# A four-layer transformer, mixture-of-experts and Mamba kernel: scan steps spread over more of the turn, and the second lane's tail moved into the experts

## What was changed

- The slots are no longer seven for each pair of heads. `SLOTS` gives the eight pairs 7, 6, 5, 4, 5, 4, 5 and 5 of them, `PLACES` tells where in the pair they stand, and six more (41 to 46) stand in the transition. Lane B's preparation is two slots shorter, and the scans stand in slots 13 to 44: 5 in pair 2, 4 in pair 3, 5 in pair 4, 4 in pair 5, 5 in each of the pairs 6 and 7, and 4 in the transition.
- Lane B's output projection, its turn back and its layer norms, which stood in pair 7 and in the transition, stand in the experts' steps 1 to 14. Its router and first small expert, which stood in the transition, follow in step 14, and `B0`, at which the small experts' steps begin, goes from 3 to 12.
- The gate z is copied out of bank 7 and its SiLU is taken later in one instruction. Bank 7 is no longer used by lane A's first projection, so two waits go; a few more are set differently, and tiles are placed apart that now live at the same time.
- At the start of a turn, `scores(0, 1)` comes ahead of the last four `values`, on banks 4 and 5 alone.
- The first third of the gate's low weights is loaded after the last weighing of the values, and only the last third waits for the scan to be done.

The diff, cut to its core:

```diff
@@ -199,6 +201,7 @@
         e2, gate2 = piece(NT, lane="B"), piece(NT, lane="B")
         pr2 = piece(NT, E2, lane="B")
         pT2 = piece(S, dt=F32R, lane="B")
+        again("B", SCANNED)
         su = piece(2, S, lane="B")
         hid_b = piece(NHID - 8, S, lane="B")
         NB_A = (NJ - NHID) % NHID
...
@@ -373,12 +376,15 @@
                 return PER_A[name] * self.turn if name in PER_A else PER_B[name] * (self.turn - 1)
 
         NU = NI * DS
-        PER = 7
-        XP = 6
-        DECAY, SCAN, READ, SUM = XP + 8, XP + 9, XP + 10, XP + 11
-        SUMMED = SUM + NU - 1
+        SLOTS = (7, 6, 5, 4, 5, 4, 5, 5)
+        PLACES = {7: (0, 1, 2, 3, 4, 5, 6), 6: (0, 1, 3, 4, 5, 6), 5: (0, 1, 3, 4, 6), 4: (0, 2, 4, 6), 3: (1, 3, 5)}
+        START = [sum(SLOTS[:p]) for p in range(NP + 1)]
+        XP = 5
+        DECAY, SCAN, READ, SUM = XP + 7, XP + 8, XP + 9, XP + 10
+        END = SUM + NU
+        BY, BX = 11, 12
         TURN, LW, LD = 10, 11, 12
-        B0 = 3
+        B0 = 12
         NEXT = 28
         WCH = 11
 
...
@@ -388,10 +394,10 @@
 
 
         def rope_bank(n):
-            return bk[(7, 0, 1, 2, 6, 5, 6, 4)[n] if n < 8 else (5, 6, 5, 5)[n % 4]]
+            return bk[(3, 0, 1, 2, 6, 4, 6, 5)[n] if n < 8 else (5, 6, 5, 5)[n % 4]]
 
         def value_bank(i):
-            return bk[(4, 5, 3, 4, 5, 4, 5, 4)[i]]
+            return bk[4 + i % 2]
 
         def value_part(i):
             return divmod((0, 2, 4, 6, 1, 3, 5, 7)[i], 2)
...
@@ -487,9 +499,11 @@
                     for p in range(NP):
                         if A and p + 3 < NP:
                             load_wqk(p + 3)
-                        for k in range(PER * p, PER * p + PER):
+                        for k in range(START[p], START[p + 1]):
                             slot(k)
                     if not A:
+                        for k in range(START[NP], END):
+                            slot(k)
                         store_out()
                         break
                     sp.wait_ge(sem["proj_made"], since("proj_made") + 4 * NP)
...
@@ -498,12 +512,14 @@
                         wait_stored(sp, NQK + 3)
                     load_wu(0)
                     sp.wait_ge(sem["pv_made"], since("pv_made") + NP)
+                    load_wg(0)
+                    for k in range(START[NP], END):
+                        slot(k)
                     sp.wait_ge(sem["wo_made"], since("wo_made") + NP)
-                    if B:
-                        sp.wait_ge(sem["hc_done"], since("hc_done") + NU)
                     for c in range(NJ // WCH):
                         w = slice(c * WCH * P, (c + 1) * WCH * P)
-                        sp.dma_start(wg_l[:, w].bitcast(F32), wg_low[:, w]).then_inc(sem["wg_low_in"], 16)
+                        if c:
+                            load_wg(c)
                         sp.wait_ge(sem["wg_low_in"], since("wg_low_in") + 16 * (c + 1))
                         sp.dma_start(wd[:, c * WCH:(c + 1) * WCH, :].rearrange(flat), wd_in[:, w]).then_inc(sem["wd_in_"], 16)
                         sp.wait_ge(sem["wd_in_"], since("wd_in_") + 16 * (c + 1))
...
@@ -557,8 +573,6 @@
 
                     if L is laneB and k == 0:
                         pe.wait_ge(sem["y_copied_a"], since("y_copied_a"))
-                        if A:
-                            pe.wait_ge(sem["rope_terms"], since("rope_terms") + 1)
                     else:
                         pe.wait_ge(sem["y_copied_" + L.name], since("y_copied_" + L.name) + k)
                     for t in range(NT):
...
@@ -577,7 +591,7 @@
                     if 1 <= i <= NI:
                         pe.wait_ge(sem["xin_done"], since("xin_done") + i)
                     elif i > NI:
-                        pe.wait_ge(sem["sz_done"], since("sz_done") + i - NI)
+                        pe.wait_ge(sem["z_kept"], since("z_kept") + i - NI)
                     c = slice(i * P, (i + 1) * P)
                     mm3(bk[7][:, :], win_h[:, c], win_l[:, c], laneB.xT_h[:, :], laneB.xT_l[:, :])\
                         .then_inc(sem["xz_made"], 1)
...
@@ -607,16 +621,12 @@
                 def slot(k):
                     if not B:
                         return
-                    if k in (1, 2, 4, 5):
-                        xz((1, 2, 4, 5).index(k))
+                    if k < 2 * NI:
+                        xz(k)
                     if k == XP:
                         xproj()
                     if k == XP + 2:
                         spread_dt()
-                    if k == SUMMED + 1:
-                        out_proj()
-                    if k == SUMMED + 3:
-                        turn_y(laneB, 1)
                     if 0 <= k - SUM < NU:
                         sum_states(k - SUM)
 
...
@@ -642,11 +652,9 @@
 
                 def up2(j):
                     c = slice(j * P, (j + 1) * P)
-                    if j == 0:
-                        wait_xT(laneB, 1)
-                    else:
+                    if j:
                         pe.wait_ge(sem["relu_done"], since("relu_done") + j)
-                    if j == 1 and A:
+                    elif A:
                         pe.wait_ge(sem["combT_done"], since("combT_done") + 1)
                     mm3(bk[3][:, :], w1_h[:, c], w1_l[:, c], laneB.xT_h[:, :], laneB.xT_l[:, :]).then_inc(sem["up2_made"], 1)
                     if j:
...
@@ -665,6 +673,9 @@
                 def step_b(t):
                     if not B:
                         return
+                    if t == 2:
+                        logits2()
+                        up2(0)
                     if t == 6:
                         down2(0)
                     if t == 7:
...
@@ -692,8 +703,6 @@
                     if kind == 0:
                         pe.wait_ge(sem[f"wqk{h}"], since(f"wqk{h}") + 16 * (p // 2 + 1))
                     if p == 0 and since.turn:
-                        if kind == 0 and since.turn >= 2:
-                            pe.wait_ge(sem["x_out"], since("x_out"))
                         if kind == 1:
                             pe.wait_ge(sem["silu_done"], since("silu_done"))
                     if p == 1:
...
@@ -713,8 +722,6 @@
 
                     if un == 0:
                         pe.wait_ge(sem["rope_sum"], since("rope_sum") + 2 * p + 2)
-                    if p == 0 and un == 1:
-                        pe.wait_ge(sem["v_kept"], since("v_kept") + 3)
                     if p or un == 2:
                         pe.wait_ge(sem["exp_done"], since("exp_done") + (8 * p - 2, 8 * p, 8 * p + 4)[un])
                     for qb in UNITS[un]:
...
@@ -779,9 +786,9 @@
                     if B:
                         turn_y(laneB, 0)
                     if A:
+                        scores(0, 1)
                         for n in range(4, 2 * NT):
                             values(n)
-                        scores(0, 1)
                         project(1, 0)
                         project(1, 1)
                         scores(0, 2)
...
@@ -790,28 +797,32 @@
                     if B:
                         turn_xn(laneB, 0)
 
+                def place(p, n):
+                    if n in PLACES[SLOTS[p]]:
+                        slot(START[p] + PLACES[SLOTS[p]].index(n))
+
                 def period(p):
 
 
-                    ahead, more, k = p + 1 < NP, p + 2 < NP, PER * p
+                    ahead, more = p + 1 < NP, p + 2 < NP
                     if ahead:
                         scores(p + 1, 0)
                     if p:
                         weigh(p - 1)
-                    slot(k)
+                    place(p, 0)
                     if ahead:
                         scores(p + 1, 1)
                     if more:
                         project(p + 2, 0)
-                    slot(k + 1)
+                    place(p, 1)
                     if p:
                         spread_inverse(p - 1)
                     if more:
                         project(p + 2, 1)
-                    slot(k + 2)
+                    place(p, 2)
                     if ahead:
                         scores(p + 1, 2)
-                    slot(k + 3)
+                    place(p, 3)
                     if more:
                         project(p + 2, 2)
                     turn_probs(p, 0)
...
@@ -904,23 +913,34 @@
                         if A:
                             period(p)
                         else:
-                            for k in range(PER * p, PER * p + PER):
+                            for k in range(START[p], START[p + 1]):
                                 slot(k)
                     if A:
                         weigh(NP - 1)
+                    slot(START[NP])
+                    if A:
                         spread_inverse(NP - 1)
+                    slot(START[NP] + 1)
+                    if A:
                         project_out(NP - 1)
                         turn_y(laneA, 1)
-                    if B:
```

(142 more changed lines are left out.)

9 lines of the change are left out of this document (2 added, 7 removed).

## The program it belongs to

```python
x = x + ln(attention(ln(x)))      # 16 heads of 64, causal, rotary
x = x + ln(moe(ln(x)))            # 64 experts, 6 chosen, and a shared one of double width
x = x + ln(mamba(ln(x)))          # below
x = x + ln(moe2(ln(x)))           # squared ReLU, 8 experts and a shared one

# mamba
x_in, z = split(x @ W_in.T)                         # 256 channels each
x_conv = silu(conv1d(x_in, 4 taps) + conv_b)
dt, B, C = split(x_conv @ W_xproj.T)                # 1, 16, 16
delta = softplus(dt @ W_dt.T + b_dt)
# for each of 16 states s, over the 512 positions:
h[s] = exp(delta * A[s]) * h[s] + delta * B[s] * x_conv
y = sum_s(h[s] * C[s]) + x_conv * D
out = (y * silu(z)) @ W_out.T

# moe2, the router
p = trunc(softmax of the top 2 of x @ Wr)
```

## Where the time went without the edit

| | |
|---|---|
| Time, median of 3 runs | 2682.95 us (2679.84 to 2683.06) |
| The profiled execution, its own time | 2690.09 us |
| Its span in the profile | 2688.0 us |
| TensorE matmul busy | 2156.5 us (80%) |
| VectorE busy | 1740.0 us (65%) |
| ScalarE busy | 1203.2 us (45%) |
| GpSimd busy | 1002.6 us (37%) |
| Chain that ended last, by engine | PE 46%, DVE 24%, issue 12%, ACT 7%, DMA 5% |

### Its profile

The page is one execution under the profiler, slowest core; times in us unless marked ns, Lnnn a source line. Parts: engine busy times, 40 slices in busy tenths (PEclk is TensorE's granted clock), DMA queues, the critical chain, the costliest instruction groups (busy, mean ns, idle before and its releaser), DMA issues.

```text
span 2688.0 us, 30182 instructions
## 1 busy us (share of the span) xinstructions
PE 2156.5 (80%) x10016; PEld 1314.5 (49%) x10016; DVE 1740.0 (65%) x3010; ACT 1203.2 (45%) x2526; POOL 1002.6 (37%) x717
## 2 busy tenths in 40 slices
PE   2878888897888978898788977889778887879475
PEld 1546544554445544465445644455444654446212
DVE  3434579555885569655796558946597556965594
ACT  2545355444544354353553535443554535435220
POOL 0105335251543415353352614535153442526150
PEclk9998889898998989999898989989999898989655
DMA  7105235241444315343253324434153532533260
GB/s 304 40 20 163 77 111 164 93 136 54 162 118 135 113 56 168 97 141 94 80 172 113 112 79 126 157 96 145 56 157 95 152 97 79 170 112 114 85 200 15
DMA packets 150522, 313.15 MB, mean 116 GB/s; under 512 B 19808, under 2 KB 29024, under 8 KB 149472
## 3 DMA queue, kind: packets, MB, share of 16 engines
q1 hardware_dynamic: 150368, 311.25, 37.2%
HBM read 298.98 MB, written 12.19 MB: 116 GB/s over the span
## 4 chain that ended last, share of the span: by engine, by line
PE 46%; DVE 24%; issue 12%; ACT 7%; DMA 5%; POOL 2%; SPq 1%; DVEq 0%; POOLq 0%; ACTq 0%
DVE work_b L1223 7%; PE bank L848 6%; DVE work_b L1231 5%; PE bank L604 4%; PE score_banks L724 4%; PE bank L756 4%; PE score_banks L544 4%; PE score_banks L545 3%; PE score_banks L546 3%; PE bank L544 3%; PE bank L545 2%; PE bank L546 2%; ACT work L1015 2%; PE score_banks L776 2%; DMA work<-c_rows 2%
## 5 line engine op out<-in xcount | busy, mean ns | idle before, releaser
L1015 ACT ACTIVATE work<-score_banks,work 128x128 f32<-128x128 f32 (+3 forms) x512 | 264.7, 527 | 453.9 <-DVE work L1316 453.6
L604 PE MATMUL bank<-work_b,ident_r 128*128 128x512 f32 x512 | 319.3, 710 | 147.1 <-DVE work_b L1231 140.6
L1223 DVE TENSOR_TENSOR_SCAN work_b<-work_b 128x512 f32<-128x512 f32 x256 | 365.1, 1427 | 45.0 <-POOL work_b L1509 23.1
L1316 DVE TENSOR_REDUCE work<-score_banks 128x2 f32<-128x256 f32 (+3 forms) x256 | 204.2, 818 | 229.9 <-PE score_banks L727 229.9
L1509 POOL TENSOR_TENSOR work_b<-work_b 128x512 f32<-128x512 f32 x176 | 238.3, 1357 | 218.7 <-DVE work_b L1223 163.1
L1542 POOL TENSOR_TENSOR work_b<-work,work_b 128x512 f32<-128x512 f32 x136 | 200.1, 1475 | 192.6 <-ACT work_b L1099 177.6
L1097 ACT ACTIVATE work<-score_banks 128x512 f32<-128x512 f32 x264 | 158.3, 600 | 221.0 <-PE score_banks L546 186.7
L724 PE MATMUL score_banks<-work 64*128 64x128 f32 (+3 forms) x1024 | 220.9, 511 | 30.2 <-POOL work L1520 30.2
L1025 ACT ACTIVATE headr<-bank 128x512 f32<-128x512 f32 x320 | 176.3, 596 | 141.9 <-PE bank L746 141.1
L1520 POOL TENSOR_TENSOR work<-work 128x512 f32<-128x512 f32 x64 | 108.0, 1687 | 303.3 <-DVE work L1309 302.8
L1542 POOL TENSOR_TENSOR work<-work,work_b 128x512 f32<-128x512 f32 x128 | 174.7, 1369 | 107.7 <-ACT work_b L1099 93.9
(11 more groups left out here) (233 smaller groups left out, 4515.4 us busy)
## 6 DMA issues: line engine op xcount, KB each, us to landing
work_b<-bc_rows SPq DMA_DIRECT2D x352, 256.0 KB, 3.4
work<-c_rows SPq DMA_DIRECT2D x512, 128.0 KB, 3.1
headr<-bc_rows SPq DMA_DIRECT2D x160, 256.0 KB, 3.4
workr<-wqk_split SPq DMA_DIRECT2D x64, 512.0 KB, 4.4
workr<-wg_low SPq DMA_DIRECT2D x24, 704.0 KB, 4.3
work<-in_wd SPq DMA_DIRECT2D x24, 704.0 KB, 4.1
workr<-wu_low SPq DMA_DIRECT2D x32, 512.0 KB, 4.6
wqk_split<-workr SPq DMA_DIRECT2D x16, 256.0 KB, 10.8
```

The source lines that it names most:

```text
L604: mm(bk[7][:, :], ident, hc[:, m % 2, :], start=(m % DS == 0), stop=(m % DS == DS - 1))\
L1015: ac(prob[:, p % 2, j, PROB_OFF[qb]:PROB_OFF[qb] + N], score_part(p, qb, j), ACT.Exp, bias=nmax[:, c:c + 1], accum_out=rsum[:, p % 2, c:c ...
L1223: V.tensor_tensor_scan(hs[:, m % 2, :], dA[:, m % 2, :], dBu[:, m % 2, :], 0.0, ALU.mult, ALU.add)\
L1316: last = V.tensor_reduce(nmax[:, 2 * qb:2 * qb + 2], score_banks[:, o:o + 2, c0:c0 + P * (qb + 1)], AX.X, ALU.max, negate=True)
```

## On the chip

Change in run time: -4.0%.

The changed kernel takes 2574.47 us, the median of 4 runs (2568.74 to 2583.82), against 2682.26 us for the kernel before in the same comparison. The ratio is 0.9603, with a 95% interval of 0.9573 to 0.9633: 4.0% or 108 us faster, outside the range of 2598 to 2672 us that was forecast. The profiled execution took 2572.73 us, its span is 2570.6 us. TensorE's matmuls are busy for 2115.3 us (82%) and VectorE for 1728.1 us (67%).

What follows compares the result with a forecast made beforehand. VectorE, with TensorE close behind, was taken to bound pairs carrying scans, and TensorE the experts. Terms -17 + 2 + 2 + 7 - 1 = -7 us over seven turns gave -49 us, so 2634 us, between 2598 and 2672.

Steps and rivals of the forecast that it cites:

- mechanism for the pairs: Attention pairs carrying scans: VectorE bounds them with TensorE close behind, so removing scan steps saves 1.3 us each or more.
- Nine steps out of pairs 2 to 5: Pairs 2 to 5: 12 us at 1.3 each, more where VectorE stops being the limit; -17 us a turn taken.
- Pair 7 and the transition: Pair 7 gains five steps, loses output projection and a turn: +2; transition gains four steps, loses lane B's norm: +2.
- Lane B's tail among the experts: Experts' steps gain output projection, turns, router and first small expert on a bound TensorE: +7 us a turn.
- The start of the turn: Start of each turn: the earlier scores give -1 us.
- Pair 0: Pair 0 of a turn: no term in the prediction's sum, listed in the stage table as forecast 0.
- Turns 0 and 8 "hardly change": Turns 0 and 8, outside the seven turns that hold both lanes: hardly any change.
- way to the slower side: Pairs give back only 12 us, lane A's norms +5, experts' order +9: 4 us more per turn, 2711 us; slower 0.10.

## Looking back

### Why the forecast of 2634 us had the direction right and the size wrong

The main cause of the gain is that scan steps left the attention pairs whose limit was VectorE, for pair 7 and the transition, where VectorE and TensorE waited. With the scans alone put back, the changed kernel took 2660.9 in place of 2574.5 us, which is 86.5 of the 108 us gained. That VectorE was the limit is shown by cutting, in the kernel with the scans put back, its share and TensorE's share of a scan step one at a time: with seven eighths of the product with C left out the time fell by 76 us, 58 of them in pairs 2 to 5; with seven eighths of TensorE's sum left out it did not fall (2665.0 against 2660.9 us). The second cause is one call moved ahead in TensorE's order at the start of a turn: with it alone put back the kernel took 2601.7 us, 27 more.

The forecast's mechanism for the pairs held, and its sizes did not. It added up to -7 us for a turn, and -17.9 were measured. Of the 10.9 us between them the experts make up 4.5, the start of the turn 2.8, pair 0 another 2.0 and pairs 2 to 5 also 2.0; 0.1 us is pair 1's, and pairs 6 and 7 with the transition take 0.5 back. The step that failed most is the experts': the forecast charged the whole of lane B's tail as time added, and put at nothing the wait of TensorE behind those steps, which shrank by more than 3 us a turn.

Point by point, for one of the turns that hold both lanes:

- **Nine steps out of pairs 2 to 5, forecast at -17 us: 19.0 measured.** The forecast took 1.3 us a step, and then the fall of a pair with four steps to an estimated 18 us; it is 18.6. The spread itself gives 17.5 us in turn 3 and 16.8 in the mean. Of that, 3.4 may be that the gate behind the first half of the scan left these pairs too: with the scans put back, pairs 4 and 5 take 49.6 us in place of twice 23.1; no run moves the gate alone. The rest is pair 2, which with the same six steps takes 21.4 in place of 23.3 us: its first scan starts 1.4 us into the pair in place of 5.3, and VectorE's waits of 1.46 and 1.14 us ahead of it in the kernel before fall to one of 0.34.
- **Pair 7 and the transition, forecast at +4 us: +4.5.** The net was right, and in part by luck. The forecast took 2.5 us off pair 7 for lane B's output projection and a turn back, and more off the transition for lane B's norm. With the scans alone put back the stretch from pair 6 to the experts is only 1.0 us shorter than before (48.2 against 49.2). Against that, the nine steps cost less than it charged: 5.5 us in the mean, where it had 4.5 for the first five alone. A kernel with the transition's four steps put into pairs 3, 5 and 6 shows that they are nearly free in the transition (55.0 us for the stretch, against 53.2 with them) and dear elsewhere (2645.3 us in all, a part of which is the gate's move into pair 5).
- **Lane B's tail among the experts, forecast at +7 us: +2.5. This is the term that was mis-sized most.** Its first half came as said: up to the end of the last of the 33 up projections the experts take 89.1 in place of 82.6 us, +6.5, on a TensorE that is busy for 95% of their later steps. But the stretch from there to the next turn, for which the forecast has no term, went from 23.4 to 19.4 us. Before, TensorE waited there for the next turn's first weights, 3.7 to 4.6 us in each of turns 1 to 6:

TensorE and SyncE's queue at the end of turn 3, kernel before:

```profile
1231.94 0.58 SPq L449 DMA_DIRECT2D workr<-wqk_split  x1
1237.58 0.76 PE L544 MATMUL bank<-xT_h_a,workr 128*128 128x512 f32 x1 [4.34 <-DMA workr<-wqk_split]
1238.14 0.63 PE L545 MATMUL bank<-xT_l_a,workr 128*128 128x512 f32 x1
1238.57 0.63 PE L546 MATMUL bank<-xT_h_a,workr 128*128 128x512 f32 x1
```

The same in the changed kernel:

```profile
1177.37 0.58 SPq L455 DMA_DIRECT2D workr<-wqk_split  x1
1182.62 0.47 PE L560 MATMUL score_banks<-xT_h_a,workr 128*128 128x512 f32 x1 [0.94 <-DVE xT_l_a L1183]
1182.94 0.39 PE L561 MATMUL score_banks<-xT_l_a,workr 128*128 128x512 f32 x1
1183.17 0.39 PE L562 MATMUL score_banks<-xT_h_a,workr 128*128 128x512 f32 x1
```

In the kernel before the load was issued 2.7 us after the last up projection (1229.2), behind eight loads of rows that took SyncE's queue 5.06 us, and TensorE stood for 4.34 us. After that its matmuls ran at the lower clock (granted 0.50 from 1237.6 to 1242.9 us), 0.43 us from one to the next (1238.14 to 1238.57) against 0.23 us now (1182.94 to 1183.17, granted 1.00). Now the load is issued 1.0 us after that point (1176.4), TensorE has lane B's last small expert and turn to do meanwhile, waits for 0.94 us, and keeps its clock. That lane B's later steps brought this about is argued from the two traces; no run isolates it, and turn 0, without lane B, has a smaller gain of its own there (23.6 to 21.1 us, the wait 4.07 to 2.34), which stays unexplained.

- **The start of the turn, forecast at -1 us: -3.8.** VectorE's second row maximum stood for 4.03 us behind four value projections on TensorE, and most of lane B's norm behind it. The forecast named the earlier scores but gave the -1 without a working; the wait that went is VectorE's. Putting that one call back cost 27 us in all. VectorE at the start of turn 3, kernel before:

```profile
944.85 0.96 DVE L1316 TENSOR_REDUCE work<-score_banks 128x2 f32<-128x768 f32 x1 [4.03 <-PE score_banks L727]
945.72 1.36 DVE L1160 TENSOR_SCALAR xn_b<-bank,mv_b,rstd_b 128x128 f32<-128x128 f32 x4
```

- **Pair 0, forecast at no change: -2.0.** The cause stays open. With the earlier copies of the gate z put back behind the convolution the kernel took 2578.5 us, the same within its interval, though in the one trace of it pair 0 took 23.1 us, 1.6 of the 2.0 back. The early copies alone don't make the pair short either: with them kept and only the scans placed elsewhere it took 22.7 and 22.6 us, in two kernels.
- **Turns 0 and 8 "hardly change": wrong by little, and in both directions.** Turn 0 is 6.2 us shorter. Turn 8's own work takes the same time, but the stretch from the start of turn 7's experts to turn 8's first norm, with lane B's late steps in it, is 16 us longer (111.5 in place of 95.4), as no next turn hides them.

The forecast's way to the slower side, norms held up by scans and TensorE stopped in the experts' order, was priced at +5 and +9 us in place of +2 and +7. The norm chain grew by 1.3 us, the experts by 2.5. Its 4 us more per turn also leave out the -1 of the turn's start.

### What to carry to other kernels

Where two lanes share fixed orders, count each engine's free time by stage, not over the span: the same scan step cost 1.6 us in a pair with a full VectorE, 0.6 us on average in pair 7 and the transition, and about half of its work in a layer norm's waits (1.3 us for 2.6 us of work). Before pricing work that moves into a full stage, look at the stage behind it, since it may fill a wait there. And when one call is moved in TensorE's order, price it by the engine that waits for its result, and by all that stands behind that wait.

### What the runs showed of the hardware

- **Less work on TensorE lowered its clock and gained nothing.** With the sums over the scan's states cut to 64 of 512 positions, in the kernel with the scans put back, the granted clock in pair 4 was 0.83 against 0.97 with whole sums, and 0.872 against 0.912 over the run (one run of the cut kernel). In the kernel before, matmuls of 512 columns follow each other at 0.43 us after TensorE's wait of 4.34 us at the end of turn 3, and at 0.23 us in the changed kernel; the granted clock there is 0.50 and 1.00, the two levels, 1.2 and 2.4 GHz. The Trainium skill (TensorE: Matmul & The Clock Gate, What's actually happening) states that the clock has just a half-rate and a full-rate state, and the two paces here agree.
- **A product of VectorE and a sum of GpSimd run one behind the other.** VectorE's timeline and GpSimd's in pair 3, kernel before:

```profile
1033.62 1.69 DVE L1231 TENSOR_TENSOR work_b<-work_b 128x512 f32<-128x512 f32 x1
1037.49 0.67 DVE L1231 TENSOR_TENSOR work_b<-work_b,headr 128x512 f32<-128x512 f32 x1
```

```profile
1032.65 2.11 POOL L1520 TENSOR_TENSOR work<-work 128x512 f32<-128x512 f32 x1 [0.38 <-DVE work L1309]
```

The product takes 0.67 us where GpSimd has begun nothing before it, and 1.69 us when GpSimd's sum, begun before it, still runs to 1034.76: it ends 0.55 us behind it, as if begun at its end. The Trainium skill (SBUF — State Buffer, SBUF: two separate sides) states that the port pair which VectorE and GpSimd share is an exclusive lock, held for a whole instruction, and the trace agrees. A share of VectorE's 21.5 us in a pair with seven steps is such waiting, counted as busy: the pair has two products of 1.69 us, and a scan of 2.04 in place of 1.21 us.
